# An attention and feed-forward kernel: a six-step unrolled pipeline, and maxima rows moved inside SBUF

## The edit

The pipeline gets a further stage on either side: normalization five pairs ahead instead of four, projection and rotation four ahead instead of three, o_norm and Wo three steps behind instead of two, the second normalization and its quantization four and five behind instead of three. The hardware loops are gone: every step is written out, and waits on register values with them. The maxima rows go from m_rows to qx with four transfers for each half, issued by ScalarE, without DRAM. The split of the maxima moves from VectorE to GpSimd. The weights are loaded from ScalarE's queue, summed at unit 6 of step -2 and scaled and rounded in steps 0 to 4 instead of -2 to 1. GpSimd's order within a step is now o_norm, second norm, first norm, split of the first half, rotation and parts, split of the second half, rounding; SyncE's order changes too.

```diff
-AT_QK = 0
-AT_MAX_TURNED = (8, 15)
-AT_V, AT_WO = 10, 13
+AT_Q, AT_K = 0, 1
+AT_WO = 6
+AT_MAX_TURNED = (7, 14)
...
-AT_XN, AT_XN2 = 11, 6
+AT_XN2, AT_XN = 5, 12
+AT_MAX_MOVED = (9, 0)
...
-FIRST_STEP, LOOP_FROM, LOOPS, LAST_STEP = -4, 3, 3, PAIRS + 2
-SETUP_STEP = -2
-WEIGHT_STEPS = (-2, -1, 0, 1)
-DRAIN = (("ffn", -1), ("step", 16), ("ffn", 0), ("ffn", 1), ("step", 17), ("step", 18), ("ffn", 2), ("ffn", 3))
+FIRST_STEP, LAST_STEP = -5, PAIRS + 4
+SETUP_STEP = 0
+WEIGHT_STEPS = (1, 2, 3, 4)
+DRAIN = (("ffn", -1), ("step", 16), ("ffn", 0), ("ffn", 1), ("step", 17), ("ffn", 2), ("step", 18), ("ffn", 3),
+         ("step", 19), ("ffn", 4), ("step", 20))
...
-    with engine.Fori(0, LOOPS) as g:
-        for k in range(LOOP_FROM, LOOP_FROM + SLOTS):
-            step(SLOTS * g + k, k % SLOTS, g + k // SLOTS)
+    for i in range(FIRST_STEP, PAIRS):
+        step(i)
...
         @block.sync
-                if live(i + 1):
-                    store_maxima(i + 1, 0)
-                if live(i + 1):
-                    load_maxima(i + 1, (s + 1) % SLOTS, 0)
...
         @block.gpsimd
+            def split_maxima(pair, b):
+
+                pool.wait_ge(S["max_done"], UNITS * pair + 8 * (b + 1))
+                nc.gpsimd.tensor_tensor(m_words[:, b, :, :, :, 0].rearrange("p k e h -> p (k e h)"),
+                                        mx[:, b].rearrange("p k e h -> p (k e h)"),
+                                        m_words[:, b, :, :, :, 1].rearrange("p k e h -> p (k e h)"), ALU.subtract
+                                        ).then_inc(S["max_split"], 1)
...
         @block.scalar
+            def move_maxima(pair, b):
+                act.wait_ge(S["mt_copied"], 2 * pair + b + 1)
+                for row in range(2 * MROWS):
+                    e, r = row // MROWS, row % MROWS
+                    act.dma_start(qx[BAND * e + ROWS + r:BAND * e + ROWS + r + 1, pair % SLOTS, b, :, :],
+                                  m_rows[HP * MROWS * e + r:HP * MROWS * (e + 1):MROWS, b, :]).then_inc(m_loaded[b], 16)
...
         @block.tensor
-                    if u == AT_WO and live(i - 2):
+                    if u == AT_WO and live(i - 3):
...
-                    if u == AT_QK and live(i + 3):
+                    if u == AT_Q and live(i + 4):
...
         @block.vector
-                    if u in AT_MAX_SPLIT and live(i + 1):
-                        b1 = AT_MAX_SPLIT.index(u)
-                        dve.wait_ge(S["max_done"], UNITS * (i + 1) + 8 * (b1 + 1))
-                        nc.vector.tensor_tensor(m_words[:, b1, :, 0], mx[:, b1].rearrange("p h e -> p (h e)"),
-                                                m_words[:, b1, :, 1], ALU.subtract).then_inc(S["max_split"], 1)
```

More of the change, by code:

```diff
@@ L28 @@
 SLOTS = 3
+CTX_SLOTS = 4
 AHEAD = 4
@@ L59 @@
-AT_MAX_SPLIT = (4, 12)
-AT_RDEN, AT_X1 = 11, 14
-FIRST_STEP, LOOP_FROM, LOOPS, LAST_STEP = -4, 3, 3, PAIRS + 2
-SETUP_STEP = -2
-WEIGHT_STEPS = (-2, -1, 0, 1)
-FFN_FROM, FFN_LOOPS = 4, 5
-DRAIN = (("ffn", -1), ("step", 16), ("ffn", 0), ("ffn", 1), ("step", 17), ("step", 18), ("ffn", 2), ("ffn", 3))
-def live(pair):
[L72 to L85, removed]
-    with engine.Fori(0, LOOPS) as g:
-        for k in range(LOOP_FROM, LOOP_FROM + SLOTS):
-            step(SLOTS * g + k, k % SLOTS, g + k // SLOTS)
-    for i in range(LOOP_FROM + LOOPS * SLOTS, PAIRS):
-        step(i, i % SLOTS, i // SLOTS)
+AT_MAX_MOVED = (9, 0)
@@ new lines, with run @@
+AT_V_COPY = 11
+AT_STATS = (0, 1)
+AT_RDEN = 2
+AT_QUANT = 3
+AT_SWAP = 5
+AT_X1 = 8
+AT_STATS2 = (9, 10)
+AT_ABSMAX2 = (7, 9, 11)
+FIRST_STEP, LAST_STEP = -5, PAIRS + 4
[3 more added lines that the diff above has]
+         ("step", 19), ("ffn", 4), ("step", 20))
+def live(pair):
+    return 0 <= pair < PAIRS
+def run(step, ffn):
+    for i in range(FIRST_STEP, PAIRS):
+        step(i)
@@ L113, in positive @@
-def positive(count):
-    return not isinstance(count, int) or count > 0
+            ffn(i)
+    for i in range(5, PAIRS + 3):
+        ffn(i)
 def xattn_ffn(nc, x, ctx_in, qk_in, vo_in, w1_t, w2_t, w3_t, rotation_in, ident_in, minus_rows_in, out):
@@ L199, in xattn_ffn @@
         qkx_loaded = [sem(f"qkx_loaded{s}") for s in range(SLOTS)]
-        ctx_loaded = [sem(f"ctx_loaded{s}") for s in range(SLOTS)]
+        ctx_loaded = [sem(f"ctx_loaded{s}") for s in range(CTX_SLOTS)]
         m_loaded = [sem(f"m_loaded{b}") for b in range(2)]
@@ L237, in _, with load_ctx @@
         def _(sp):
-            def load_ctx(pair, slot):
+            def load_ctx(pair):
+                slot = pair % CTX_SLOTS
                 sp.dma_start(ctx_t[:, slot, :], ctx_v[pair]).then_inc(ctx_loaded[slot], 16)
             sp.dma_start(qk_consts[:, :], qk_in).then_inc(S["qk_loaded"], 16)
-            load_ctx(0, 0)
+            load_ctx(0)
+            load_ctx(1)
             sp.dma_start(vo_consts[:, :], vo_in).then_inc(S["vo_loaded"], 16)
-            load_ctx(1, 1)
             for e in range(2):
@@ L249, in _, with step @@
                              ).then_inc(S["minus_loaded"], 16)
+            load_ctx(2)
             sp.dma_start(ident[:, :], ident_in).then_inc(S["ident_loaded"], 16)
[L251 to L273, removed]
+            load_ctx(3)
+            def step(i):
                 if live(i + 2):
-                    slot = (s + 2) % SLOTS
-                    wait_alone(sp, S["parts_stored"], 96 * (i + 3), S["consts_ready"], 1)
-                    if positive(i):
+                    slot = (i + 2) % SLOTS
+                    sp.wait_ge(S["parts_stored"], 96 * (i + 3))
+                    if i > 0:
                         sp.wait_ge(S["s2_ready"], UNITS * i)
@@ L285, in step @@
                 if live(i - 2):
-                    wait_alone(sp, S["rden_stored"], 16 * (i - 1), S["consts_ready"], 1)
-                    if positive(i - 2):
+                    sp.wait_ge(S["rden_done"], i - 1)
+                    if i > 2:
+                        sp.wait_ge(S["rden_loaded"], 16 * (i - 2))
+                    sp.dma_start(r_scr.rearrange("h (k n) -> (h k) n", n=DEN), rden_cols[:, :]
+                                 ).then_inc(S["rden_stored"], 16)
+                if live(i + 3):
+                    slot = (i + 3) % SLOTS
+                    sp.wait_ge(S["part3_done"], i + 4)
+                    if i >= 0:
+                        sp.wait_ge(qkx_loaded[slot], 64 * ((i + 3) // SLOTS))
+                    q_rows = q_scr[slot].rearrange("b h e c j t -> (b h e c) j t")
+                    k_rows = k_scr[slot].rearrange("b h e c j t -> (b h e c) j t")
+                    for j, n, _ in Q_PARTS:
+                        sp.dma_start(q_rows[:, j:j + n, :], parts[:, slot, 0:n, 0:T]).then_inc(S["parts_stored"], 16)
+                    for j, n, part in K_PARTS:
+                        sp.dma_start(k_rows[:, j:j + n, :],
+                                     parts[:, slot, part:part + 1, T:2 * T].broadcast_to([P, n, T])
+                                     ).then_inc(S["parts_stored"], 16)
+                if live(i - 2):
+                    sp.wait_ge(S["rden_stored"], 16 * (i - 1))
+                    if i > 2:
                         sp.wait_ge(S["o_normed"], i - 2)
@@ L291, in step @@
                                  r_scr.unsqueeze(1).broadcast_to([HEADS, HROWS, 2 * T])).then_inc(S["rden_loaded"], 16)
+                if live(i + 5) and i + 5 >= CTX_SLOTS:
+                    sp.wait_ge(S["v_ready"], i + 2)
+                    load_ctx(i + 5)
                 if live(i - 1):
-                    wait_alone(sp, S["o_copied"], 2 * i, S["consts_ready"], 1)
-                    if positive(i - 1):
+                    sp.wait_ge(S["o_copied"], 2 * i)
+                    if i > 1:
@@ L303, in step @@
[L303 to L322, removed]
+            def ffn(i):
                 if live(i - 3):
-                    wait_alone(sp, S["y_done"], i - 2, S["consts_ready"], 1)
+                    sp.wait_ge(S["y_done"], i - 2)
                     sp.dma_start(out_v[i - 3], x_all[:, i - 3, :]).then_inc(S["y_stored"], 16)
-            run(sp, step, ffn)
+            run(step, ffn)
@@ new lines, in step @@
+            def step(i):
+                s = i % SLOTS
+                if live(i - 3):
+                    pool.wait_ge(S["rden_loaded"], 16 * (i - 2))
+                    if i > 3:
+                        pool.wait_ge(S["wo_ready"], i - 3)
+                    nc.gpsimd.tensor_tensor(o_norm[:].rearrange("p b t -> p (b t)"),
+                                            o_raw[:, (i - 3) % SLOTS].rearrange("p b t -> p (b t)"), r_den[:, :], ALU.mult
+                                            ).then_inc(S["o_normed"], 1)
+                if live(i - 4):
+                    pool.wait_ge(S["g_stats"], i - 3)
+                    if i > 4:
+                        pool.wait_ge(S["g_norm"], i - 4)
+                    nc.gpsimd.tensor_scalar(f_ve[:, :], f_mv[:, 1:2], EPS, 1.0, ALU.add, ALU.mult).then_inc(S["g_eps"], 1)
```

(148 more changed lines are left out.)

279 lines of the change are left out of this document (130 added, 149 removed).

## The program it belongs to

```python
q = rotary(split_heads(Wq @ layernorm(x) + bq))      # x: (32, 64, 256)
k = rotary(split_heads(Wk @ ctx + bk))
v = split_heads(Wv @ ctx + bv)
p = softmax(einsum('bhtc,bhsc->bhts', q, k) / sqrt(8), axis=-1)
x = x + Wo @ merge_heads(p @ v) + bo
h = silu(bitlinear(layernorm(x), w1)) * bitlinear(layernorm(x), w3)
x = x + bitlinear(h, w2)
# bitlinear(x, w): act_quant(x) @ weight_quant(w).T
#   act_quant: round(x * s) / s, s = 127 / max|x| of the row
#   weight_quant: clip(round(w * s), -1, 1) / s, s = 1 / mean|w|
```

## Where the time went without the edit

| | before |
|---|---|
| median of 3 runs | 393.8 us (388.37 to 396.96) |
| the profiled execution: time | 393.48 us |
| its span | 390.8 us |
| PE busy | 286.6 us (73%) |
| VectorE (DVE) busy | 281.4 us (72%) |
| ScalarE (ACT) busy | 231.7 us (59%) |
| GpSimd (POOL) busy | 213.5 us (55%) |
| mean granted clock of TensorE | 0.885 |

### One profiled run, no edit

How to read it: one execution, slowest core, us unless ns; L and a number is a source line. 1 busy time by engine, 2 the same in 40 slices (tenths; PEclk the granted TensorE clock), 3 DMA queues, 4 the chain that set the end, 5 groups by cost and what they waited for, 6 DMA issues and landing times.

```text
span 390.8 us, 8972 instructions
## 1 busy us (share of the span) xinstructions
PE 286.6 (73%) x2660; PEld 124.6 (32%) x2660; DVE 281.4 (72%) x653; ACT 231.7 (59%) x499; POOL 213.5 (55%) x284
## 2 busy tenths in 40 slices
PE   2037679995885878786878788688688873499993
PEld 1022234331332323232333333233233221256552
DVE  4158776994888686896879789779759127389993
ACT  2110166983777484865758577757648754367871
POOL 2739966983567374766575566648112233535552
PEclk9999986997899696997889799969859888689999
DMA  8972662554736362636546473635531101001111
GB/s 257 309 163 81 130 144 86 102 145 91 152 107 115 105 126 86 124 98 112 138 83 153 103 137 93 124 109 90 133 66 33 31 32 31 0 22 47 40 55 54
DMA packets 68717, 40.09 MB, mean 103 GB/s; under 512 B 8628, under 2 KB 66004, under 8 KB 68692
## 3 DMA queue, kind: packets, MB, share of 16 engines
q1 hardware_dynamic: 66452, 37.16, 41.2%
q10 hardware_dynamic: 2240, 2.62, 2.0%
HBM read 24.30 MB, written 15.20 MB: 101 GB/s over the span
## 4 chain that ended last, share of the span: by engine, by line
PE 21%; POOL 20%; issue 18%; DMA 17%; DVE 9%; SPq 8%; ACT 4%; DVEq 1%; POOLq 1%; ACTq 0%
PE psum L559 5%; DMA r_den<-r_scr 5%; DMA den_cols<-o_raw 5%; PE psum L537 3%; DMA w_f<-in_w_t 3%; POOL o_norm L384 3%; POOL qk_rot L370 3%; POOL qk_swap L368 3%; POOL qk_cos L366 3%; PE psum L544 2%; DMA m_scr<-m_rows 2%; PE psum L646 2%; SPq L282 2%; SPq L313 2%; ACT probs L447 2%
## 5 line engine op out<-in xcount | busy, mean ns | idle before, releaser
L447 ACT ACTIVATE probs<-psum 128x512 f32<-128x512 f32 x256 | 144.7, 601 | 78.1 <-PE psum L537 75.6
L727 DVE TENSOR_REDUCE mx<-psum 128x2 f32<-128x512 f32 x256 | 166.8, 683 | 30.6 <-PE psum L544 30.2
L537 PE MATMUL psum<-qx,kx 50*128 50x256 bf16 x512 | 98.4, 300 | 30.9 <-DMA kx<-k_scr 12.4
L544 PE MATMUL psum<-kx,qx 48*128 48x256 bf16 x512 | 101.7, 308 | 16.3 <-ACT probs L447 6.7
L559 PE MATMUL psum<-probs,vx 128*32 128x256 f32 x1024 | 90.4, 430 | 1.0 <-ACT o_raw L454 0.7
L537 PEld LDWEIGHTS psum<-qx,kx 50*128 50x128 bf16 x512 | 33.5, 100 | 75.2 <-issue 34.9
L544 PEld LDWEIGHTS psum<-kx,qx 48*128 48x128 bf16 x512 | 34.4, 101 | 52.4 <-DVE mx L727 23.7
L384 POOL TENSOR_TENSOR o_norm<-o_raw,r_den 128x512 f32<-128x512 f32 x16 | 20.3, 1266 | 42.8 <-DMA r_den<-r_scr 42.8
L342 POOL TENSOR_SCALAR var_eps<-mean_var 128x1 f32<-128x1 f32 x16 | 3.8, 235 | 57.7 <-DVE mean_var L739 36.8
L559 PEld LDWEIGHTS psum<-probs,vx 128*32 128x32 f32 x1024 | 21.4, 113 | 31.9 <-issue 29.8
L646 PE MATMUL psum<-o_norm,vo_consts 128*64 128x256 f32 x64 | 15.1, 559 | 22.3 <-POOL o_norm L384 22.3
(11 more groups left out here) (77 smaller groups left out, 435.1 us busy)
## 6 DMA issues: line engine op xcount, KB each, us to landing
qx<-q_scr SPq DMA_DIRECT2D x32, 192.0 KB, 3.9
kx<-k_scr SPq DMA_DIRECT2D x32, 192.0 KB, 5.0
r_den<-r_scr SPq DMA_DIRECT2D x16, 256.0 KB
q_scr<-parts SPq DMA_DIRECT2D x16, 192.0 KB, 2.1
k_scr<-parts SPq DMA_DIRECT2D x16, 192.0 KB, 2.2
ctx_t<-in_ctx SPq DMA_DIRECT2D x16, 128.0 KB, 2.1
q_scr<-parts SPq DMA_DIRECT2D x16, 128.0 KB, 2.1
k_scr<-parts SPq DMA_DIRECT2D x16, 128.0 KB, 2.2
```

Source lines behind the costliest of these rows:

```text
L447: nc.scalar.activation(probs[:, (2 * s + b) % SLOTS, hp, e].rearrange("p k t -> p (k t)"), psum[:, S2 + u % 2, :], ACT.Exp, scale=float(HC ...
L537: return mm(psum[:, S2 + u % 2, T * k:T * k + T], kx[band, s, b, hp, P * k:P * k + P], qx[band, s, b, hp, :], start=True, stop=True)
L544: return mm(psum[:, S1 + bank, T * k:T * k + T], qx[band, s, b, hp, P * k:P * k + P], kx[band, s, b, hp, :], start=True, stop=True)
L727: nc.vector.tensor_reduce(mx[:, b, :, e].rearrange("p (k h) -> p k h", k=ST)[:, :, hp], psum[:, S1 + (s + d + v) % 3, :].rearrange("p (k t ...
```

## Timing with the edit

Run time went up by 8.2%.

The changed kernel takes 422.9 us (median of 4 runs, 421.34 to 426.06) against 394.4 us before: a ratio of 1.082 with a 95% interval of 1.066 to 1.099. It is slower; 367 us had been predicted. Ratios and their intervals compare only runs in the faster of two states into which a kernel's executions fall, so they are not the quotients of the medians beside them.

What follows compares the result with a forecast made beforehand. No engine was taken as full; the step was to fall from 17.6 to 16.0 us, held up by ScalarE's issues and GpSimd's split. Steady part, start and drain: 393.8 - 22 - 8 + 3 = 367 us, range 351 to 390.

Steps and rivals of the forecast that it cites:

- a step of 16.0 us: Steady part: the step falls from 17.6 to 16.0 us, above VectorE's work, held up by ScalarE's issues and GpSimd's split.
- the strongest way to the other side: ScalarE's eight issues, 2.1 us a step, delay exponentials and add to the step, other gains hidden: about 422 us; slower 0.11.
- The gain of the deeper pipeline: Steady part: another step of slack for late results saves 1.6 us in each of some 14 full steps, 22 us.
- PE's waits for kx and the maxima: PE's score streams wait 5.2 us for kx and 4.4 us for maxima in four steps; the change gives slack.
- The split on GpSimd: VectorE sheds two splits of 0.86 us a step, part overlapped; on GpSimd the split stands between rotation and PE's turn.
- The start: Prologue: the weight-sum wait leaves and pair 1 can be rotated right behind pair 0, counted as 8 us saved.
- The wait for the weight sums: Prologue: PE's second pair of projections waits for sums holding VectorE to 23.6 us, its bias copy to 26.4; it leaves.
- The drain: End of the kernel: two more steps, interleaved with the feed-forward, put at 3 us lost.

## Afterwards

### Why the prediction was wrong

Main cause: ScalarE issues eight maxima moves a step, in two stretches of 2.41 us, in front of work that PE waits for. With the same moves issued by SyncE the kernel took 380.4 us instead of 422.9; with only ScalarE's moves put into the kernel before, that kernel took 424.5 instead of 396.3 us, the median of its runs beside it.

The step that failed is the treatment of those issues. The prediction took 0.53 us for two of SyncE's reloads of maxima from DRAM, so 2.1 us for eight, and let them fill idle time in a step of 16.0 us; that they would add to the step was named as the strongest way to the other side, at a low chance.

- The price was mis-sized. A direct move takes 0.58 us of queue time on ScalarE and 0.57 on SyncE, over twice the 0.265 us of the reload; eight and their gaps are 4.82 us a step, not 2.1.
- Idle time was counted as if any of it could be used. ScalarE was busy 13.0 of 20 us before, so about 6 us of a 17.6 us step were free. But that slack lies in short pieces, and PE writes the scores for the exponentials into a ring of two banks, which ScalarE has to empty: a stretch of 2.41 us leaves ScalarE idle for about 1.9 us while PE's next scores wait for a bank. In all 55.7 us of ScalarE's idle stood behind issues, the weight loads of the turned scores waited 62.5 us for exponentials (29.8 with SyncE issuing), and the attention part, from the first exponential to the last, was 43.2 us longer than with SyncE issuing (288.3 against 245.1 us). With two moves a stretch on ScalarE instead of four (1.20 and 1.36 us) and the rest on SyncE the kernel took 378.3 us: that much does fit.
- PE's granted clock is a rival for part of the 43.2 us, and the runs speak against it. The rows below are 60 to 280 us (for the first two also 40 to 60 us) of the changed kernel, of the changed kernel with only the order of its drain altered, which runs the same steps here, and of the one with the moves on SyncE. They give the length, the busy time (and instructions) of PE, weight loads, VectorE, ScalarE and GpSimd, then granted clock, DMA share and GB/s.

```profile
40.00:60.00 20.00, 15.42 (x75) 5.44 (x74) 14.91 (x30) 6.84 (x16) 11.90 (x19) 0.50 0.66 143
60.00:280.00 220.00, 186.98 (x1724) 62.76 (x1724) 157.32 (x326) 139.49 (x308) 134.25 (x188) 0.80 0.49 109
```

```profile
40.00:60.00 20.00, 15.27 (x73) 5.61 (x74) 14.09 (x28) 6.75 (x16) 12.44 (x19) 1.00 0.71 151
60.00:280.00 220.00, 184.87 (x1726) 62.08 (x1725) 158.24 (x327) 140.01 (x309) 134.94 (x188) 0.86 0.49 109
```

```profile
60.00:280.00 220.00, 189.71 (x1996) 68.34 (x1994) 177.21 (x376) 160.55 (x351) 141.25 (x202) 0.91 0.55 118
```

At a mean clock of 0.80 and of 0.86 of full speed PE does the same work (1724 and 1726 matmuls), and the two attention parts last 288.3 and 287.5 us. From 40 to 60 us the one ran at 0.50 (1.2 GHz) and the other at 1.00 (2.4 GHz), with 75 and 73 matmuls. With the moves on SyncE PE does 1996 matmuls at 0.91. So the clock from 0.80 to 0.86 was worth 0.8 us; what the rest of the way to 0.91 was worth was not separated.

What the prediction said of the rest:

- The gain of the deeper pipeline, 22 us over the full steps, was right in size, but only without the issues that the forecast had included: with the moves on SyncE the attention part took 245.1 us against 270.0 before, 24.9 less. A sixteenth of it, one step, took 16.9 us before, 18.0 in the changed kernel and 15.3 with the moves on SyncE; 17.6 and 16.0 had been reckoned. PE's waits for kx and the maxima in the middle of the run (9.6 us of 71 before) went away as forecast. Which part gave the gain (depth, the unrolled steps, SyncE's shorter queue, the way without DRAM) was not separated.
- The split on GpSimd was said to help VectorE a little, two times 0.86 us a step. Putting it back on VectorE gave 419.8 to 428.4 us in four runs against 421.3 to 426.1, no difference that can be told; there it took a mean of 0.35 us, so less was shed than reckoned.
- The start, up to the first exponential, was to be 8 us shorter and is 3.3 us longer (52.2 against 48.9 us; 50.9 to 54.0 in the four other traces of kernels with this start). The wait for the weight sums did leave it. But ScalarE now issues the loads of the weights ahead of the first normalization, and GpSimd, which rotates one pair at a time, now rotates four pairs ahead of the first pair's last split:

```profile
10.94 0.60 ACT L456 ACTIVATE xn<-x_all,shift,rstd 128x256 f32<-128x256 f32 x1 [7.31 <-POOL shift L333]
```

```profile
14.76 1.27 POOL L343 TENSOR_TENSOR qk_cos<-qk_lin,rotation 128x512 f32<-128x512 f32 x1 [1.87 <-ACT qk_lin L463]
...
49.43 0.22 POOL L297 TENSOR_TENSOR mx<-mx 128x16 bf16<-128x16 f32 x1
```

  That is 34.7 us of almost unbroken GpSimd work (from 14.76 to 49.43 us) before the split that PE turns; the first normalization came at 10.94 us, against 6.68 us before. The issues of the loads explain 0.9 us of that, since shift, its input, was ready only at 10.0 us: its statistics on VectorE began at 8.00 us instead of 4.58, and why is open. All this is read from the trace and was not tried by itself.
- The drain was to cost 3 us and cost 9.1: from the last exponential to the end 81.0 us instead of 71.9. It stayed at 81 us whoever issued the moves (81.1 us with all of them on SyncE, 81.0 with half), and at 72.6 us in the kernel before with ScalarE's moves, so the moves do not cause it. Reordering the drain, so that one o_norm instead of two was to stand behind feed-forward tiles, left 79.8 us. The loss lies ahead of the seventh feed-forward tile (the first four tiles before, and the first five after, are interleaved with steps): it begins 33.0 us after the last exponential (318.9) before, 43.4 us after it (340.5) in the changed kernel, and from there to the end take 38.9 and 37.6 us. Its cause is open. The two lines are these tiles, before and after:

```profile
351.92 1.36 PE L671 MATMUL psum<-w_q,f_xqt 128*128 128x352 bf16 x8
```

```profile
383.91 1.36 PE L661 MATMUL psum<-w_q,f_xqt 128*128 128x352 bf16 x8
```

The sum of the parts (start, attention part, drain) is 3.3 + (43.2 - 24.9) + 9.1 = 30.7 us, the difference of the two spans. The 422 us named for the other side is met by luck, by other terms than were given for it: dearer issues, a gain that was not hidden, and a start and a drain that were worse.

The Trainium skill's page "DMA: Bandwidth & Descriptors" (section "Issuing engines are not separate DMA queues") says that starting DMAs from several engines only saves the sequencer's time to start them, "which is usually small relative to the DMA itself". No run shows how long one of these transfers took to land, so that comparison stays open; to start one took 0.58 us of ScalarE's queue, and for the kernel that was not small: the same transfers issued by SyncE changed it by 42.5 us.

### What to carry to other kernels

Price an issue of a transfer by a row of the same shape, not by that of another transfer, and put it on an engine that computes nothing; on an engine that has to empty a short ring of buffers, look at the longest uninterrupted stretch of issues against the ring's slack, since 1.2 to 1.4 us at a time cost nothing that could be measured here and 2.4 us cost 43. Idle share of an engine is not room for work that blocks it in one piece. A change of a pipeline that pays in the steady part can be paid for at both ends: here 24.9 us were gained and 12.4 lost (3.3 + 9.1).

### What the runs showed of the hardware

The issue time followed the transfer and hardly the engine, and the transfer with more bytes was the cheaper one: 0.58 us on ScalarE and 0.57 on SyncE for 2 KB from four partitions into one, but 0.25 us for 4 KB from DRAM into two partitions in the kernel before, in the lines of the moves on ScalarE and of that reload:

```profile
L418 ACTq DMA_DIRECT2D qx<-m_rows x128: 580/580/1172, 43.0 to 324.6; - x128
```

```profile
L266 SPq DMA_DIRECT2D qx<-m_scr x64: 230/252/265, 46.2 to 307.2; - x64
```

An instruction of ScalarE that was already running went on while its queue issued: the exponential at 209.52 us (0.60 us long) and the moves at 209.53 us overlap. The next exponential began at 211.99 us, behind the last issue.

The split of 128x16 took 0.17 to 1.24 us on VectorE before (median 0.55), 0.21 to 0.22 us on GpSimd after, and 0.17 to 1.06 us (median 0.17) with the split alone put back on VectorE. What lengthens it on VectorE is not shown.

```profile
L749 DVE TENSOR_TENSOR mx<-mx x32: 170/546/1240, 38.5 to 302.9; 128x16 bf16<-128x16 f32 x32
```

```profile
L297 POOL TENSOR_TENSOR mx<-mx x32: 214/216/223, 41.6 to 318.3; 128x16 bf16<-128x16 f32 x32
```

```profile
L697 DVE TENSOR_TENSOR mx<-mx x32: 165/172/1058, 42.0 to 322.1; 128x16 bf16<-128x16 f32 x32
```
